# Table copies of a relational graph layer moved to ScalarE, and a strided sum over eight kinds written as three contiguous additions

### Which function is being tuned?

```python
def _rgcn_layer(x, W, SW, b, src, dst, rel):
    xt = jnp.einsum('nd,rde->rne', x, W)          # 8 transformed rows per node
    msg = xt[rel, src]                            # one row per edge, 212,500 of them
    agg = jax.ops.segment_sum(msg, dst, num_segments=x.shape[0])
    return jax.nn.relu(agg + x @ SW + b)

# layer 0: edge_in = x[src] * edge_weight; msg = relu(edge_in @ W_msg + b_msg)
#          x = layernorm(x + relu(segment_sum(msg, dst) @ W_out + b_out))
# layers 1 and 2: x = layernorm(x + _rgcn_layer(_rgcn_layer(x, w1, ...), w2, ...))
```

### What was edited?

ScalarE now copies both halves of the table. VectorE no longer copies; it waits for each of ScalarE's copies before it masks that half, and does its masking and summing together at the end of its half step, where the reduction already stood. The sum over the kinds becomes three additions of contiguous halves: 512 columns, 256 columns and 128 columns wide, all with two inputs in SBUF, the first two in place.

```diff
@@ table_free
             if trim:
-                need(eng, sems.pick, PICKS * st.n - 1)
+                need(eng, sems.pick, PICKS * (st.n - 1) + 3)
@@ act_nodes
                 need(nc.scalar, sems.tst[st.u], loaded(st) - 16)
+                nc.scalar.activation(tab[:, st.u, 0:H], ps_tab[0][:, :], ACT.Copy
+                                     ).then_inc(sems.tabd, 1)
                 nc.scalar.activation(tab[:, st.u, H:RD], ps_tab[1][:, :], ACT.Copy
                                      ).then_inc(sems.taba, 1)
@@
-        PICKS = 4
+        PICKS = 6
@@ dve_pick
             for h in range(2):
-                if h:
-                    v.wait_ge(sems.taba, st.n + 1)
+                v.wait_ge((sems.tabd, sems.taba)[h], st.n + 1)
@@ dve_own_row
             need(nc.vector, sems.joined, st.n - OWN_ROWS + 1)
-            nc.vector.wait_ge(sems.pick, PICKS * st.n + 3)
-            nc.vector.tensor_reduce(out=own_row_of(st.b),
-                                    in_=picked[:, :].rearrange("p (r e) -> p e r", r=R), axis=AX,
-                                    op=ALU.add).then_inc(sems.pick, 1)
+            for k, to in enumerate((picked[:, 0:4 * D], picked[:, 0:2 * D], own_row_of(st.b))):
+                w = 4 * D >> k
+                nc.vector.wait_ge(sems.pick, PICKS * st.n + (3 + k))
+                nc.vector.tensor_tensor(out=to, in0=picked[:, 0:w], in1=picked[:, w:2 * w],
+                                        op=ALU.add).then_inc(sems.pick, 1)
@@ dve_nodes
-            st = stage(PRODUCTS[layer] + 1) if layer < 2 else None
-            if st is not None:
-                nc.vector.wait_ge(sems.prod, st.n + 1)
-                need(nc.vector, sems.tst[st.u], loaded(st) - 16)
-                nc.vector.tensor_copy(tab[:, st.u, 0:H], ps_tab[0][:, :]).then_inc(sems.tabd, 1)
-                if trim:
-                    dve_pick(layer, sems, st)
@@ dve_nodes, last stage
             if st is not None:
+                dve_pick(layer, sems, st)
                 dve_own_row(sems, st)
```

### What did one profiled run look like?

The page is one execution under the profiler, slowest core; times in us unless marked ns, Lnnn a source line. Parts: engine busy times, 40 slices in busy tenths (PEclk is TensorE's granted clock), DMA queues, the critical chain, the costliest instruction groups (busy, mean ns, idle before and its releaser), DMA issues.

```text
span 6105.1 us, 45352 instructions
## 1 busy us (share of the span) xinstructions
PE 2649.9 (43%) x11892; PEld 2079.8 (34%) x11892; DVE 2702.4 (44%) x5892; ACT 600.7 (10%) x1334; POOL 4563.8 (75%) x4835
## 2 busy tenths in 40 slices
PE   6345444445555544444444444443333333333333
PEld 5234333334434333233232232323333333333333
DVE  6998888777666623333333333332222122222221
ACT  3122211112111100000000000000000000000000
POOL 7777777777777677777777777767777777777777
PEclk9677766666666666666666666665555555555555
DMA  6233333332332222222222222222222222222222
GB/s 182 62 100 88 90 85 87 84 88 83 88 87 83 83 70 77 80 80 77 80 78 79 80 77 80 80 76 58 60 60 59 60 59 60 60 59 60 60 59 57
DMA packets 265748, 468.98 MB, mean 77 GB/s; under 512 B 102460, under 2 KB 155364, under 8 KB 265476
## 3 DMA queue, kind: packets, MB, share of 16 engines
q0 software_dynamic: 154112, 315.93, 20.7%
q1 hardware_dynamic: 110212, 149.64, 7.0%
q10 hardware_dynamic: 1152, 0.39, 0.0%
HBM read 343.56 MB, written 122.05 MB: 76 GB/s over the span
## 4 chain that ended last, share of the span: by engine, by line
POOL 49%; issue 16%; PE 0%; DMA 0%; DVE 0%; POOLq 0%; ACT 0%; SPq 0%; DVEq 0%; ACTq 0%
POOL rows L689 49%; PE bank L1034 0%; POOLq L600 0%; DMA rows<-rel_table,rel_index 0%; DMA rel_table<-tab 0%; DMA rows<-msg_table,msg_index 0%; DVE picked L1073 0%; DMA kind_of<-kind_line 0%; PE bank L794 0%; DVE tab L1094 0%; PE bank L1048 0%; ACT tab L973 0%; DMA kind_line<-weight 0%; DVE normed L1106 0%; POOLq L127 0%
## 5 line engine op out<-in xcount | busy, mean ns | idle before, releaser
L689 POOL DMA_INDIRECT rows<-rel_table,rel_index x3152 | 2981.0, 946 | 1013.5 <-issue 960.4
L689 POOL DMA_INDIRECT rows<-msg_table,msg_index x1600 | 1514.9, 947 | 492.4 <-issue 484.6
L794 PE MATMUL bank<-work,rows 128*128 128x128 f32 x6304 | 1150.6, 352 | 673.9 <-ACTq L662 673.9
L794 PEld LDWEIGHTS bank<-work,rows 128*128 128x128 f32 x6304 | 1080.5, 262 | 813.4 <-ACTq L662 749.8
L794 PE MATMUL bank<-onehot,rows 128*128 128x128 f32 x3328 | 647.8, 367 | 991.7 <-ACT rows L657 969.4
L1034 PE MATMUL bank<-wr,feat 128*128 128x512 f32 x784 | 622.7, 940 | 895.9 <-ACT feat L993 894.8
L794 PEld LDWEIGHTS bank<-onehot,rows 128*128 128x128 f32 x3328 | 587.8, 269 | 1085.5 <-ACT rows L657 1047.2
L772 DVE SCALAR_TENSOR_TENSOR rows<-rows,weight,bank 128x128 f32<-128x128 f32 x1600 | 438.5, 341 | 344.2 <-DMA rows<-msg_table,msg_index 344.0
L1034 PEld LDWEIGHTS bank<-wr,feat 128*128 128x128 f32 x784 | 215.8, 304 | 1098.3 <-ACT feat L993 915.9
L1094 DVE COPY tab<-bank 128x512 f32<-128x512 f32 x196 | 135.2, 690 | 819.3 <-PE bank L1034 818.3
L1073 DVE TENSOR_TENSOR picked<-bank,chosen 128x512 f32<-128x512 f32 x392 | 264.0, 690 | 497.6 <-ACT tab L973 490.6
(11 more groups left out here) (126 smaller groups left out, 1434.1 us busy)
## 6 DMA issues: line engine op xcount, KB each, us to landing
rel_table<-tab SPq DMA_DIRECT2D x196, 512.0 KB, 2.9
rows<-rel_table,rel_index POOLq DMA_INDIRECT x3152, 2.5
rows<-msg_table,msg_index POOLq DMA_INDIRECT x1600, 2.6
x_dram<-normed SPq DMA_DIRECT2D x98, 64.0 KB, 2.1
xin<-x_dram SPq DMA_DIRECT2D x98, 64.0 KB, 2.0
xin<-in_x_dram SPq DMA_DIRECT2D x97, 64.0 KB
out_dram<-normed SPq DMA_DIRECT2D x97, 64.0 KB, 1.6
tab<-in_x_dram SPq DMA_DIRECT2D x24, 256.0 KB, 5.3
```

Source lines behind the costliest of these rows:

```text
L689: nc.gpsimd.indirect_dma_start(rows[:, u, t, :], None, table, bass.IndirectOffsetOnAxis(ap=table_index[:, g, t:t + 1], axis=0)).then_inc(e ...
L794: ins = nc.tensor.matmul(total, tile, hot[:, t, :], start=t == 0, stop=t == TPG - 1)
```

### What were the times without the change?

| what | before |
|---|---|
| time, median of 3 runs | 6108.85 us (6108.1 to 6109.35) |
| the profiled execution: its time, its span | 6106.81 us, 6105.1 us |
| busy: POOL, DVE, PE, ACT | 4563.8 us (75%), 2702.4 us (44%), 2649.9 us (43%), 600.7 us (10%) |
| chain that ended last | POOL 49%, issue 16%; every other part 0% |
| POOL's idle time in front of gathers | 1463.3 us issue (4,799 times), 53.1 us table stores (2 times), 7.8 us PE (11 times) |
| copy of a half of the table, 196 each | VectorE 690 ns, ScalarE 591 ns |

### What happened to the run time?

Change in run time: +0.56%.

| | before | after |
|---|---|---|
| time, median of 8 runs each | 6108.54 us (6107.49 to 6111.12) | 6142.85 us (6139.81 to 6145.59) |
| ratio | 1 | 1.0056, 95% interval 1.0045 to 1.0067 |
| span of the profiled execution | 6105.1 us | 6133.3 us |
| busy: DVE, ACT, POOL | 2702.4, 600.7, 4563.8 us | 2488.5, 695.6, 4587.8 us |

What follows compares the result with a forecast made beforehand. The prediction took GpSimd's back-to-back gathers to bound the kernel. It added 27 us for lengthened gathers to 6109 us, giving 6136, less a little for additions missing a gather's start: 6133 us, range 6110 to 6185.

Steps and rivals of the forecast that it cites:

- What bounds the kernel: In every stage the change touches, GpSimd's gathers and issue gaps are the path; VectorE's saving of some 1.2 us per block: 0 us.
- The lengths of the additions: VectorE's three new additions per block: 0.69 us for 512 columns, about 0.42 for 256, 0.28 for 128, together 1.39 us.
- The mechanism: Additions reading both inputs from SBUF lengthen a GpSimd gather when they run into its start.
- The price of one meeting: A gather whose start an addition runs into goes from 0.94 to 1.08 us, 0.14 us more.
- The count of meetings: Each of 196 blocks' additions lengthen one gather once: 27 us; none is 0 us, two per block 55 us.
- The full-length hold: GpSimd held for the additions' full length in every block: 196 x 1.39 = 272 us, 6383 us; chance one in twenty.
- The way to no slowdown: Short SBUF instructions slip between GpSimd's accesses, giving 6110 us; chance of a time within 0.2% 0.30.
- Drains: At the two ends of layers, ScalarE's second copy lengthens the way to the table store: 1 to 3 us in all.

### Why was the prediction right, and where two of its terms were off?

**The main cause.** GpSimd's gathers follow each other without a pause, so whatever lengthens one lengthens the kernel. Each of the three new additions reads both inputs from SBUF, and a gather that starts while such an addition runs waits for it to end. In the trace after, 120 gathers are longer by 34.3 us in all; the timed medians differ by 34.3 us. With the additions turned back into the strided reduction, and all else of the change kept, the kernel took 6097.07 us beside 6097.36 us for the kernel before on the same chip. With the additions put into the kernel before and nothing else changed, it took 6118.55 us. With one input of every addition moved to PSUM, no gather that started under one was longer (none of 259), and the kernel took 6105.9 us; in its profiled execution GpSimd waited 7.4 us more for table stores at the ends of layers 0 and 1, where the PSUM bank came free later.

**What bounds the kernel: right.** The prediction said that gathers and their issue gap are the path and that what VectorE saves is worth nothing. VectorE is busy for 2488.5 us and not 2702.4, and the later masking together with ScalarE's second copy moved the time by 0.3 us, less than can be measured.

**The lengths of the additions: right.** 0.69, 0.42 and 0.28 us were worked out; the trace after has 0.69, 0.43 and 0.30 us.

**The mechanism: right.** The prediction said that an addition with both inputs in SBUF lengthens a gather whose start it overlaps, and took it from one pair of rows, a gather of 1.08 us that began while such an addition ran. The Trainium skill, page "SBUF — State Buffer", section "Who interferes with whom", says that a VectorE instruction with two SBUF inputs contends with a GpSimd instruction that reads SBUF, and that a reduction on this chip never does. The traces agree: 91 of the 94 gathers that started under a wide addition in layer 1 were longer, while none of the 285 under the reduction was longer by more than 12 ns.

**The price of one meeting: too small.** The prediction took 0.14 us for each longer gather; the mean is 0.286 us. The pair of rows it used showed an addition that was nearly through: it began 0.56 us before the gather and lasted 0.87, so that 0.31 us of it were left. In the trace after, a gather is longer by the rest of the addition less about 0.13 us: 0.45 us for gathers that started 0.1 us into the 512-wide addition, 0.37 us at 0.2 us, 0.14 us at 0.4 us.

**The count of meetings: too large.** One for each of 196 blocks was taken; there were 120. In layer 1 nearly every block had one (91 in 98 blocks, 29.3 us); in layer 0 only 29 (5.0 us), since there the 512-wide addition often began just after a gather had started, and that gather stayed at 0.94 us. The two errors pull in opposite directions: 196 x 0.14 = 27 us against 120 x 0.286 = 34 us. That is why 6133 us came near 6142.85 us: partly luck, as the sum was better than its factors.

**The full-length hold: rightly held unlikely.** 272 us would have come if GpSimd stood still for all of each addition (6109 + 272 is 6381 us; the prediction wrote 6383). It stands still only if the addition is there first. The Trainium skill, page "SBUF — State Buffer", section "SBUF: two separate sides", says that whichever of the two starts first gets the shared pair of ports for the whole instruction and that the other fully blocks. The trace agrees in one direction only: a gather that starts 0.05 us or more behind an addition waits for its end, but an addition that began 0.05 us into a gather of 0.94 us ran beside it at its usual length (the two wide ones 1.15 us together). An addition gives way only to a gather that starts from 0.03 us before it to 0.045 us after it, and then by at most 0.07 us (20 of 588 additions). The measurement decides: these additions matter to a gather only around its start.

**The way to no slowdown** (short SBUF instructions slip through) did not come, and shortness alone is no shelter. None of 7 gathers that began under the 128-wide addition was longer in after, but they all began within its first 0.03 us; where the additions lay otherwise, 6 of 59 were, by 0.5 us together. Of the 128-wide scaling with one tensor input from SBUF to SBUF (0.35 us, the rows that this way rested on), 3 of 14 gathers in after that began under it were longer, by 0.04 to 0.05 us each. A short instruction can cost little, as its rest is short. The 512-wide addition is the one that counts, with 30 of the 34 us. With one of its inputs in PSUM and the narrower two unchanged, the longer gathers under it were gone and the kernel took 6107.2 us beside 6097.36 us before.

**Drains.** 1 to 3 us were estimated for ScalarE's second copy where layers end, and then left out of the sum 6109 + 27 = 6136 us. POOL's waits for the table stores were 53.1 us before and 52.4 us after, 53.7 us with the reduction put back: nothing that can be told from zero.

### What carries over to other kernels?

Where GpSimd issues gathers back to back, look at where the inputs of VectorE's instructions lie, and not only at how long they run: three additions of 1.4 us with both inputs in SBUF cost 34 us in 196 blocks, and the strided reduction of 1.9 us in their place cost none. Keep one input of such an addition in PSUM if the bank can be spared (with all additions so changed every layer kept its old length, and the kernel was 8.5 us slower than before, most of it in the drains, where the bank came free later), or keep the slower instruction, when VectorE is not the bound. An instruction with one input that goes from SBUF to SBUF is not safe either: a cast of 0.69 us made one gather 0.36 us longer, and another, already under way when the cast began, 0.22 us. To price a meeting from an existing trace, take the offset between the two starts with the lengthening, and ask where in the gather's period the new instruction will begin.

### What did the runs show of the hardware that was not expected?

To additions with two SBUF inputs a gather of 0.94 us is sensitive only at its start: 35 gathers that started about 0.1 us ahead of a 512-wide addition with two SBUF inputs took their usual time, and 16 that started 0.1 us into one took 0.45 us more. The addition gives way only when the two start together: with a gather's start from 0.03 us before to 0.045 us after its own it ran up to 0.07 us longer, and otherwise never. So the same additions cost 21.2 us or 34.3 us, depending on the moment between two gathers at which they begin. A cast with one input, from SBUF to SBUF, is another matter: four gathers that were already 0.14 to 0.36 us under way when a cast of 0.69 us began became longer, by 0.01 to 0.22 us, each ending 0.12 us after the cast.
